# Graph attention layer on one core: adding the edge sums to stored rows instead of overwriting them, with the skip product of the edges' target nodes left out

**Profiler page.** One profiled execution on the slowest core, in us unless ns is written; L12 is line 12 of the kernel. 1 busy time (PEld: TensorE's weight loads), 2 busy tenths in 40 slices (PEclk: granted clock), 3 DMA queues, 4 the chain that ended last, 5 costly groups with the idle time before them and its releaser, 6 DMA issues.

```text
span 985.5 us, 17562 instructions
## 1 busy us (share of the span) xinstructions
PE 913.7 (93%) x6307; PEld 828.7 (84%) x6307; DVE 838.1 (85%) x1936; ACT 552.0 (56%) x1166; POOL 542.7 (55%) x508
## 2 busy tenths in 40 slices
PE   0499999999999999999999999999999999999941
PEld 0499999899899999999999999999999999999810
DVE  3598888989989899898898998989989989899741
ACT  1366656656566566565665655655656656666400
POOL 2654555665565565565565565566555656555131
PEclk9999999999999999999999999999999999999955
DMA  4355445455555555555555555655555655555221
GB/s 143 95 176 171 152 154 184 163 165 186 165 177 180 169 172 187 179 168 185 181 175 173 190 172 170 183 182 170 188 171 169 194 172 172 189 180 167 73 81 18
DMA packets 66997, 161.09 MB, mean 163 GB/s; under 512 B 13982, under 2 KB 29558, under 8 KB 66910
## 3 DMA queue, kind: packets, MB, share of 16 engines
q1 hardware_dynamic: 46502, 109.77, 33.5%
q0 software_dynamic: 18864, 48.88, 17.5%
q10 hardware_dynamic: 1544, 1.32, 0.4%
HBM read 98.04 MB, written 64.31 MB: 165 GB/s over the span
## 4 chain that ended last, share of the span: by engine, by line
PE 92%; DVE 2%; DMA 2%; issue 1%; POOL 1%; ACT 1%; SPq 0%; DVEq 0%; POOLq 0%; ACTq 0%
PE ps_y L1137 19%; PE ps_y L1142 9%; PE ps_qs L1152 9%; PE ps_kv L1152 9%; PE ps_hT L1125 9%; PE ps_sums L1184 5%; PE ps_qs L1157 5%; PE ps_y L1144 5%; PE ps_kv L1175 5%; PE ps_kv L1157 5%; PE ps_hT_edge L1097 4%; PE ps_kv L1178 2%; PE ps_qs L1162 2%; PE ps_e L1115 2%; PE ps_kv L1167 1%
## 5 line engine op out<-in xcount | busy, mean ns | idle before, releaser
L502 POOL TENSOR_TENSOR rstd<-var_eps,minus_half 128x6 f32<-128x6 f32 x98 | 133.3, 1360 | 261.6 <-DVE var_eps L865 261.6
L510 POOL DMA_INDIRECT x_edge<-in_x,tile_rows x196 | 202.1, 1031 | 76.7 <-issue 59.9
L627 ACT ACTIVATE normed<-x_in,shift,rstd 128x256 f32<-128x256 f32 x391 | 221.2, 591 | 0.0
L1137 PE MATMUL ps_y<-w_qs_high,hT_high 128*128 128x256 f32 (+1 forms) x782 | 218.5, 302 | 0.0
L1137 PE MATMUL ps_y<-w_qs_low,hT_high 128*128 128x256 f32 (+1 forms) x782 | 202.3, 281 | 0.0
L843 DVE TENSOR_TENSOR hT_low<-ps_hT,hT_high 128x512 fp32r<-128x512 f32 x196 | 134.2, 685 | 41.0 <-ACT hT_high L647 40.3
L880 DVE TENSOR_TENSOR x_in<-ps_y,x_in 128x512 f32<-128x512 f32 x196 | 134.4, 686 | 34.1 <-PE ps_y L1144 33.4
L1142 PE MATMUL ps_y<-w_qs_high,hT_low 128*128 128x256 f32 (+1 forms) x782 | 155.9, 281 | 0.0
L1137 PEld LDWEIGHTS ps_y<-w_qs_high,hT_high 128*128 128x128 f32 (+1 forms) x782 | 147.8, 189 | 0.0
L1137 PEld LDWEIGHTS ps_y<-w_qs_low,hT_high 128*128 128x128 f32 (+1 forms) x782 | 147.7, 189 | 0.0
L523 POOL DMA_INDIRECT out_rows<-final,tile_rows x98 | 102.6, 1047 | 53.5 <-issue 19.1
(11 more groups left out here) (152 smaller groups left out, 1928.4 us busy)
## 6 DMA issues: line engine op xcount, KB each, us to landing
x_in<-in_x SPq DMA_DIRECT2D x97, 512.0 KB, 6.2
out_rows<-x_in SPq DMA_DIRECT2D x97, 512.0 KB, 3.2
dst_row<-dst_table SPq DMA_DIRECT2D x98, 64.0 KB, 5.5
x_edge<-in_x,tile_rows POOLq DMA_INDIRECT x196, 3.3
e_in<-in_edge_attr,tile_rows POOLq DMA_INDIRECT x98, 6.2
out_rows<-final,tile_rows POOLq DMA_INDIRECT x98, 2.5
final<-dst_table SPq DMA_DIRECT2D x7, 56.0 KB
x_in<-in_x SPq DMA_DIRECT2D x1, 336.0 KB, 6.4
```

What stands on the lines that cost most here:

```text
L502: pool.tensor_tensor(rstd[n % AHEAD][:, :], var_eps[:, :], minus_half[:, :], ALU.pow)\
L510: pool.indirect_dma_start(out=to, out_offset=None, in_=table[:, :], in_offset=bass.IndirectOffsetOnAxis(ap=tile_rows[:, n, k:k + 1], axis= ...
L627: done = act.activation(normed[0:p, j, :], x_in[n % XR][0:p, j, :], ACT.Relu, scale=rstd[r][0:p, 2 + j:3 + j], bias=shift[r][0:p, 2 + j:3 ...
L1137: pe.matmul(at, hT[pair][:, k, c, 0:p], w_qs[part][:, c, D:2 * D], start=c == 0 and part == 0, stop=False)
```

**Old kernel.**

- median of 3 runs: 987.05 us (986.74 to 988.0)
- the profiled execution: 987.26 us, its span 985.5 us
- TensorE matmul busy: 913.7 us, 93% of the span
- VectorE, ScalarE, GpSimd busy: 838.1, 552.0, 542.7 us
- chain of waits, by engine: TensorE 92%, VectorE 2%, DMA 2%

**Task.**

```python
N, E, NIN, H, C = (50000, 12500, 256, 8, 32)
h = relu(layernorm(x))
q = h @ Wq + bq;  k = h @ Wk + bk;  v = h @ Wv + bv
e = edge_attr @ We
k_j = k[src] + e;  v_j = v[src] + e;  q_i = q[dst]
alpha = sum over the 32 channels of a head (q_i * k_j) / sqrt(32)
alpha = softmax of alpha over the edges with the same dst
out = segment_sum(v_j * alpha, dst)
result = x + out + h @ Ws + bs
```

**Patch.** The query product alone is left of `project_dst` (256 columns in place of 512, `ps_q`). The skip product of the target nodes, and x, are not recomputed: the scatter adds the segment sums to the rows that the dense part has stored (`compute_op=ALU.add`; the last scatters too). The bias bv - bk moves from the skip's row into the bias of keys and values, so that the bias matmul of `ps_kv` gets 512 columns in place of 256. `skip_and_x` is gone, and so is `add_sums`: ScalarE copies the sums from PSUM to `final` (`keep_sums`), one step later than VectorE added them, right after `attr_T`. VectorE's `segments` now waits for the sums of the tile before, TensorE's `segment_sums` for ScalarE's copy of the tile before, and the gather waits for the transposes of the edge attributes in place of `skip_and_x`. At the start the four bias rows lie in a node buffer, so the third node group is loaded later, behind the first loads of target rows; one low part and one transfer take the place of three. Two instructions are added to the tables of step 2.

```diff
+        bias_row = x_in[AHEAD - 1][0:1, :, :].rearrange("p j d -> p (j d)")
...
-            for n in range(AHEAD):
+            for n in range(AHEAD - 1):
                 load_x(n)
...
             load_row(0)
             load_row(1)
+            sp.wait_ge(s_bias_cut, 4)
+            load_x(AHEAD - 1)
...
             def gather(n):
                 r = n % ER
-                wait(pool, s_part, n + 1 - ER)
+                wait(pool, s_eT, n + 1 - ER)
...
                     in_=final[:, m, :], in_offset=None,
-                    bounds_check=N - 1, oob_is_err=False).then_inc(s_scattered, 16)
+                    bounds_check=N - 1, oob_is_err=False, compute_op=ALU.add).then_inc(s_scattered, 16)
...
+            def keep_sums(m):
+                act.wait_ge(s_sums, m + 1)
+                act.activation(final[:, m, :], ps_sums, ACT.Copy).then_inc(s_final, 1)
...
                 attr_T(n)
+                if n > BEHIND:
+                    keep_sums(n - BEHIND - 1)
                 if b >= 0 and n % GT == 1:
                     exps(b)
...
             shares(GROUPS - 1)
+            for m in range(TILES - BEHIND - 1, TILES):
+                keep_sums(m)
...
-            def skip_and_x(n):
-                dve.wait_ge(s_qs, n + 1)
-                dve.tensor_tensor(final[:, n, :], ps_qs[:, D:2 * D], x_edge[n % ER][:, 1, :], ALU.add)\
-                    .then_inc(s_part, 1)
...
                 dve.wait_ge(s_row[m % 2], 16 * (m // 2 + 1))
+                wait(dve, s_sums, m)
                 dve.tensor_tensor(same[m % 2][:, :], dst_row[m % 2][:, :],
...
-            def add_sums(m):
-                dve.wait_ge(s_sums, m + 1)
-                dve.tensor_tensor(final[:, m, :], final[:, m, :], ps_sums, ALU.add).then_inc(s_final, 1)
...
-            def product(to, which, w, low_ready=None):
+            def product(to, which, w, n, low_ready=None):
...
-                        pe.matmul(to, high[:, c, :], w[part][:, c, :], start=c == 0 and part == 0,
+                        pe.matmul(to, high[:, c, :], w[part][:, c, 0:n], start=c == 0 and part == 0,
...
-                product(ps_qs[:, :], 1, w_qs, lambda: pe.wait_ge(s_hT_low, n + 1))
-                pe.matmul(ps_qs[:, :], ones2[:, :], bias2[:, 0:2 * D], start=False, stop=True)\
-                    .then_inc(s_qs, 1)
+                product(ps_q, 1, w_qs, D, lambda: pe.wait_ge(s_hT_low, n + 1))
+                pe.matmul(ps_q, ones2[:, :], bias2[:, 0:D], start=False, stop=True)
...
-                product(ps_kv[:, :], 0, w_kv)
-                pe.matmul(ps_kv[:, 0:D], ones2[:, :], bias2[:, 2 * D:3 * D], start=False, stop=False)\
+                product(ps_kv[:, :], 0, w_kv, 2 * D)
+                pe.matmul(ps_kv[:, :], ones2[:, :], bias2[:, D:3 * D], start=False, stop=False)\
                     .then_inc(s_src, 1)
...
                 pe.wait_ge(s_weighted, m + 1)
+                wait(pe, s_final, m)
                 pe.matmul(ps_sums, same[m % 2][:, :], weighted[:, :], start=True, stop=True).then_inc(s_sums, 1)
```

More of the change, by code:

```diff
@@ L197, in build @@
         ps_sums_bank = bank("ps_sums")
-        ps_qs = bank("ps_qs")
+        ps_q_bank = bank("ps_q")
         ps_kv = bank("ps_kv")
@@ L566, in _ @@
                 out=out[:, :], out_offset=bass.IndirectOffsetOnAxis(ap=fix_rows[:, 0:1], axis=0),
-                in_=fixed, in_offset=None, bounds_check=N - 1, oob_is_err=False).then_inc(s_fix_out, 16)
+                in_=fixed, in_offset=None, bounds_check=N - 1, oob_is_err=False, compute_op=ALU.add).then_inc(s_fix_out, 16)
             pool.wait_ge(s_fix_out, 16)
@@ L580, in _ @@
                             in_=staged(k), in_offset=None,
-                            bounds_check=N - 1, oob_is_err=False).then_inc(s_scat[k], 16)
+                            bounds_check=N - 1, oob_is_err=False, compute_op=ALU.add).then_inc(s_scat[k], 16)
                 for k in range(SLOTS):
@@ L586, in _ @@
         def _(act):
[L587 removed]
+            for k, given in enumerate((bq, bk, bv, bs)):
                 act.dma_start(bias_row[:, k * D:(k + 1) * D], given.rearrange("(a b) -> a b", a=1))\
                     .then_inc(s_bias_in, 16)
[L590 removed]
             for c in range(KC):
@@ L819, in scatter_tables @@
                     .then_inc(s_cols, 1)
+                dve.scalar_tensor_tensor(out=span_skip[:, :], in0=dst_col[:, 1:TILES + 1], scalar=1 / APART,
+                                         in1=limit[:, :], op0=ALU.mult, op1=ALU.is_lt).then_inc(s_over, 1)
+                dve.wait_ge(s_over, 2)
+                dve.wait_ge(s_cols, 4)
+                dve.scalar_tensor_tensor(out=scatter_rows[:, :], in0=span_skip[:, :], scalar=float(SKIP),
+                                         in1=scatter_rows[:, :], op0=ALU.mult, op1=ALU.add).then_inc(s_over, 1)
             def end_tables():
@@ L986, in step @@
                 y_add(n, 1)
-                if behind >= 0:
-                    add_sums(behind)
             dve.wait_ge(s_bias_in, 64)
-            dve.tensor_tensor(bias_row[:, D:2 * D], bias_row[:, D:2 * D], bs_row[:, :], ALU.add)\
-                .then_inc(s_bias_cut, 1)
+            dve.tensor_tensor(bias_row[:, 2 * D:3 * D], bias_row[:, 2 * D:3 * D], bias_row[:, D:2 * D],
+                              ALU.subtract).then_inc(s_bias_cut, 1)
             dve.wait_ge(s_bias_cut, 2)
-            dve.tensor_tensor(bias_row[:, D:2 * D], bias_row[:, D:2 * D], bias_row[:, 2 * D:3 * D],
-                              ALU.subtract).then_inc(s_bias_cut, 1)
+            dve.tensor_copy(bias_high, bias_row[:, :]).then_inc(s_bias_cut, 1)
             dve.wait_ge(s_bias_cut, 3)
[L997 to L1002, removed]
+            dve.tensor_tensor(bias_low, bias_row[:, :], bias_high.bitcast(F32), ALU.subtract).then_inc(s_bias_cut, 1)
             dve.wait_ge(s_weights, 16 * 5 * KC)
@@ L1156, in product @@
                 for c in range(KC):
-                    pe.matmul(to, low[:, c, :], w[0][:, c, :], start=False, stop=False)
+                    pe.matmul(to, low[:, c, :], w[0][:, c, 0:n], start=False, stop=False)
             def project_dst(n):
                 pe.wait_ge(s_hT_edge, n + 1)
-                product(ps_qs[:, :], 1, w_qs, lambda: pe.wait_ge(s_hT_low, n + 1))
-                pe.matmul(ps_qs[:, :], ones2[:, :], bias2[:, 0:2 * D], start=False, stop=True)\
-                    .then_inc(s_qs, 1)
+                product(ps_q, 1, w_qs, D, lambda: pe.wait_ge(s_hT_low, n + 1))
+                pe.matmul(ps_q, ones2[:, :], bias2[:, 0:D], start=False, stop=True)
             def project_src(n):
-                product(ps_kv[:, :], 0, w_kv)
-                pe.matmul(ps_kv[:, 0:D], ones2[:, :], bias2[:, 2 * D:3 * D], start=False, stop=False)\
+                product(ps_kv[:, :], 0, w_kv, 2 * D)
+                pe.matmul(ps_kv[:, :], ones2[:, :], bias2[:, D:3 * D], start=False, stop=False)\
                     .then_inc(s_src, 1)
```

26 lines of the change are left out of this document (8 added, 18 removed).

**Estimate beforehand.** TensorE's unbroken line of matmuls was taken to bound the loop. Its gain of 67.3 us, less 29.3 of new waits, plus 2.9 behind the loop, made 40.9 us off 987.26: 946 us, range 931 to 967.

**Effect.** Run time went down by 4.2%.

The changed kernel takes 944.99 us (median of 4 runs, 944.51 to 947.12) where the kernel before took 987.22 us beside it (4 runs): a ratio of 0.9576, with a 95% interval of 0.9559 to 0.9592. The forecast was 946 us in a range of 931 to 967. The profiled execution itself took 947.12 us, its span 945.3 us.

The account below looks back on a forecast made before the run.

Parts of the forecast that it names:

- TensorE's gain: Loop matmuls: net six go from 512 to 256 columns, saving 0.687 us a step, 67.3 us over 98 steps.
- The wait for the first node pair: TensorE's second node transposes wait for VectorE's low part of the first pair: 0.15 us in 63 ordinary steps, 9.5 us.
- the rival without new waits: TensorE keeps its whole loop gain, plus 3.4 us behind the loop: 916.6 us; chance 0.09.
- Group-end steps and successors: TensorE waits 0.44 us in 12 group-end steps (5.3 us), 0.99 more in 12 steps after them (11.9 us).
- First eleven steps: Loop start: 2.0 us lost in the first four steps, 0.7 us in one following a group's end.
- The tail: Ten tiles behind the loop: comparison needn't follow the addition, 10 x 0.34 us less 0.5, a gain of 2.9 us.
- The adding scatter: GpSimd's scatter in the loop: no loss taken, as idle time hides it; cost bounded by twice a plain scatter's, 2.1 us.
- late gathers: Rival: added reads delay the gathered attributes by 2.5 us, 0.25 us a step missing, 16 us: 962 us; chance 0.17.
- GpSimd as the bound: Rival: a scatter above 3.4 us makes GpSimd's step exceed 9.1 us; about 1069 us at four times 1.05; chance 0.08.

Follow-up runs that it names:

- the copy later: Changed kernel, with ScalarE's copy of the segment sums moved behind the fourth node group's normalisation, ahead of the keys: 935.54 us, ratio 0.9483 to the kernel before.
- The wide query: Changed kernel, with the query's seven matmuls 512 columns wide again, the second half going to PSUM that nobody reads: 999.36 us, ratio 1.0129 to the kernel before.
- the copy on VectorE: Changed kernel, with the copy of the segment sums made by VectorE at its step's end, none by ScalarE: 936.21 us, ratio 0.9487 to the kernel before.
- the last kernel: Changed kernel with the copy later, the split sums, edge statistics behind hT_low after group ends, and VectorE's comparison waiting only for sums of two tiles ago: 920.00 us.
- the split sums: Kernel with the copy later, with the group's reciprocal and shares moved to VectorE's next step, behind the edge statistics and ahead of hT_low: 924.34 us.
- the plain scatter: Changed kernel, with the loop's scatter overwriting instead of adding: 946.31 us, ratio 0.9588 to the kernel before.
- experiment 18944: Not a run's number: 18944 counts packets in the plain scatter's run, the changed kernel with the loop's scatter overwriting instead of adding: 946.31 us.

**Why the prediction was right, and where it was not.**

- **TensorE's gain** held: 0.115 us between the query's matmuls, and steps of 9.105 - 0.687 us wherever nothing waits (8.42 measured with the copy later). The wide query shows that it is the whole cause. The rival that the additions leaving VectorE give the time is out, by the wide query and by the copy on VectorE. The Trainium skill, "TensorE: Matmul & The Clock Gate", Back-to-back issue gap, would have made a query matmul some 33 ns shorter, an estimate from its two spacings. The trace does not agree: 232 and 115 ns, so 117 ns.
- **The wait for the first node pair** came with the mechanism that I gave, 0.126 us where I had 0.15, but in 50 steps, not 63: I had counted in the twelve with n % 7 = 0 (and one that lies behind the last distance), where TensorE's extra work leaves 0.03 us. With these that is 6.7 us for 9.5. Moving the copy shows that its place alone makes this wait. So the rival without new waits (916.6 us) is out, though the last kernel comes near its time.
- **Group-end steps and successors** gave 12 x 0.42 = 5.1 us and 12 x 0.92 = 11.0 us of waits, for 5.3 and 11.9. VectorE's unbroken row of work makes the successors' wait, as I had it, and as the split sums show. But the 0.28 us for the copy in my 0.99 are not a price of its place: with the copy later the step stays at 9.80 us. There `hT_edge_low` and the matmuls that ask for it both come some 0.27 us earlier, so the copy's place adds to the group-end step alone.
- **First eleven steps**: 2.5 us of waits in the first four, for 2.0, and 1.2 in the other seven, for 0.7.
- **The tail is the step that failed.** "10 x 0.34 = 3.4 us, less 0.5 ...: 2.9". Of the 0.34 us only 0.26 were there (2.27 to 2.01): the comparison starts 0.07 us later than ScalarE's copy, which waits for the same sums (901.47 and 901.40 in the timeline), where the addition of before had started at once. And the faster tiles ran into their rows: nine distances came to 20.3 us, 20.4 before, since three comparisons waited for rows of targets by 1.6 us together and the first tile's sums for ScalarE's copy by 0.6. I had not asked when the rows land: they take 3.6 us there (2.9 before) and are only asked for two tiles ahead. From the last tile to the end it takes 26.0 us, 25.2 before. So the tail lost 0.6 us, where 2.9 of gain were forecast; the missing 3.5 us are made up by 2.8 us less waiting in the loop. That the sum came out within 1 us is thus in part luck: two errors of some 3 us cancel. The earlier comparison shows what the tiles waited for: of the 3.2 us that it takes off them, 2.3 come from the comparison leaving the chain (nine distances, 2.01 to 1.755 us), the rest from late rows, which cost 0.4 us in place of 1.2. Why the end behind the last tile differs between kernels (24.3 to 26.3 us in the profiles) stays open, and so does the 2 us that the profiled execution lies above the others.
- **The adding scatter** costs the loop nothing, as taken, and my bound of twice held: 1.57 times on GpSimd, 1.5 times to the landing. The rivals with late gathers and with GpSimd as the bound are out by the plain scatter. The gathered rows do land 2.8 us later than with a plain scatter (5.8 us, 3.0 there, 4.4 in the kernel before, all from 400 to 500 us), but VectorE waits for none of them in the loop. In the tail, where nothing covers it, 2.01 us from scatter to scatter leave GpSimd 0.47 us of slack.

**What to carry to other kernels.**

When the engine that bounds a loop gets faster, list for each of its inputs by how much it is early, and see which list of another engine the replacement work goes into: here 0.28 us in front of one copy gave back 9 us that the same copy, five instructions later, does not cost. A burst of work on one engine at a group's border costs what it exceeds that engine's slack in one step; cut in two over neighbouring steps it fits. A tail without overlap has its own chain, transfers included, and an operation taken out of it is worth only what the next load allows.

**What the runs showed of the hardware.**

An adding scatter of 128 rows took GpSimd 1.64 us and a plain one 1.05 us. With the adding one the queue of GpSimd's transfers has 28352 packets, with the plain one of the experiment 18944, so 28352 - 18944 = 9408 more, 96 for each of the 98 tiles, while the page's counters of bytes read and written stayed the same. A plain scatter is 48 packets (four behind the loop of the kernel before, from 944.2 to 953.3 us, are 192), so an adding one makes 144, three times as many. The Trainium skill, "Collectives: The Full Stack", The bandwidth ceiling, has the addition of a ReduceScatter read two sources with a descriptor for each, at half a copy's rate. The trace does not show a doubling of the packets but three times as many; the landings come near the half rate in the tail (4.8 us for 2.6) and not in the loop (3.8 for 2.5). The granted clock of TensorE was 1.00 in the loop, the level of 2.4 GHz, and 0.50 from 898 us on, the level of 1.2 GHz (0.57 is the mean from 890 to 945 us). The fall came with a wait of 4.48 us in which TensorE stood idle, ahead of the last transposed shares. The kernel before has the same wait, and a clock of 0.50 from 945 us on. The same two matmuls of the sums take 0.59 us in the loop and 1.22 us behind it, as the timeline of the changed kernel has them:

```profile
483.61 0.59 PE L1177 MATMUL ps_sums<-weighted,same 128*128 128x256 f32 x2
...
902.15 1.22 PE L1177 MATMUL ps_sums<-weighted,same 128*128 128x256 f32 x2 [0.79 <-DVE weighted L929]
```

So a chain through TensorE behind the loop is priced by rows from behind the loop.
